# Pairwise field products: stores of 32 KB per partition from four slots, in place of 16 KB from eight

**Profiler page.** How to read it: one execution, slowest core, us unless ns; L and a number is a source line. 1 busy time by engine, 2 the same in 40 slices (tenths; PEclk the granted TensorE clock), 3 DMA queues, 4 the chain that set the end, 5 groups by cost and what they waited for, 6 DMA issues and landing times.

```text
span 1354.7 us, 5238 instructions
## 1 busy us (share of the span) xinstructions
PE 381.2 (28%) x1552; PEld 298.1 (22%) x1552; DVE 1129.5 (83%) x257; ACT 78.5 (6%) x137; POOL 0.7 (0%) x6
## 2 busy tenths in 40 slices
PE   6333322323223232232222322223222332223200
PEld 4222212212222122222222222222222222222200
DVE  7999979879798897988979789797897978979980
ACT  2100000000000000000000000000000000000000
POOL 0000000000000000000000000000000000000000
DMA  9999999999999999999999999999999999999996
GB/s 375 432 402 430 430 426 431 418 432 431 421 430 417 431 431 424 432 417 432 431 421 432 415 432 429 425 432 413 432 429 427 432 414 433 427 425 431 432 431 278
DMA packets 42968, 571.07 MB, mean 422 GB/s; under 512 B 4688, under 2 KB 5840, under 8 KB 6224
## 3 DMA queue, kind: packets, MB, share of 16 engines
q1 hardware_dynamic: 42960, 570.97, 99.6%
HBM read 34.08 MB, written 536.87 MB: 421 GB/s over the span
## 4 chain that ended last, share of the span: by engine, by line
DMA 77%; DVE 17%; issue 2%; PE 0%; SPq 0%; ACT 0%; DVEq 0%
DMA out_dram<-products 77%; DVE products L248 17%; DMA w_in<-in_L_rec_W_dram 0%; PE proj L201 0%; DVE products L246 0%; SPq L118 0%; PE t_psum L189 0%; PE w_psum L181 0%; ACT a_t L159 0%; SPq L129 0%; DVEq L233 0%; DVEq L236 0%
## 5 line engine op out<-in xcount | busy, mean ns | idle before, releaser
L248 DVE TENSOR_TENSOR products<-proj,b_in 128x4096 f32<-128x4096 f32 (+1 forms) x256 | 1127.3, 4415 | 180.3 <-DMA out_dram<-products 180.1
L201 PE MATMUL proj<-w_t,a_t 64*128 64x64 f32 x1024 | 250.7, 423 | 893.4 <-DVE products L248 889.0
L201 PEld LDWEIGHTS proj<-w_t,a_t 64*128 64x128 f32 x1024 | 227.6, 325 | 950.7 <-DVE products L248 758.4
L159 ACT COPY a_t<-t_psum 64x512 f32<-64x512 f32 x128 | 74.1, 579 | 1170.5 <-PE t_psum L189 1170.5
L189 PE MATMUL t_psum<-ident,a_in 128*64 128x128 f32 x512 | 135.7, 418 | 1.6 <-DMA a_in<-in_r_inputs_A_dram 1.6
L189 PEld LDWEIGHTS t_psum<-ident,a_in 128*64 128x64 f32 x512 | 69.0, 158 | 26.4 <-DMA a_in<-in_r_inputs_A_dram 2.0
L246 DVE TENSOR_TENSOR products<-proj,b_in 128x2048 f32<-128x2048 f32 x1 | 2.3, 2292 | 10.0 <-PE proj L201 10.0
L181 PE MATMUL w_psum<-ident,w_in 128*64 128x128 f32 x16 | 5.0, 417 | 6.8 <-DMA w_in<-in_L_rec_W_dram 6.8
L152 ACT COPY w_t<-w_psum 64x256 f32<-64x256 f32 x8 | 3.1, 384 | 25.1 <-PE w_psum L181 25.1
L181 PEld LDWEIGHTS w_psum<-ident,w_in 128*64 128x64 f32 x16 | 1.5, 142 | 7.6 <-issue 5.7
L152 ACT ACT_TABLE_LOAD x1 | 1.3, 1283 | 0.7 <-PEq L266 0.7
## 6 DMA issues: line engine op xcount, KB each, us to landing
out_dram<-products SPq DMA_DIRECT2D x255, 2048.0 KB, 34.6
a_in<-in_r_inputs_A_dram SPq DMA_DIRECT2D x15, 1024.0 KB, 36.9
b_in<-in_r_inputs_B_dram SPq DMA_DIRECT2D x15, 1024.0 KB, 39.1
out_dram<-products SPq DMA_DIRECT2D x2, 1024.0 KB, 8.3
b_in<-in_r_inputs_B_dram SPq DMA_DIRECT2D x2, 512.0 KB, 5.1
a_in<-in_r_inputs_A_dram SPq DMA_DIRECT2D x1, 896.0 KB, 10.0
w_in<-in_L_rec_W_dram SPq DMA_DIRECT2D x1, 448.0 KB, 8.3
a_in<-in_r_inputs_A_dram SPq DMA_DIRECT2D x1, 128.0 KB, 4.3
```

The costliest lines, as they stand in the source:

```text
L159: nc.scalar.copy(a_t[:, g % 2, :], t_psum[g % 2][:]).then_inc(a_copied, 1)
L201: last = nc.tensor.matmul(proj[g % PROJ_SLOTS][:, q * E:(q + 1) * E], a_t[:, g % 2, q * P:(q + 1) * P], w_t[:, g * GROUP + q, :], start=Tr ...
L248: nc.vector.tensor_tensor(o[:, r0:FIELDS], p_chunk[:, r0:FIELDS], b_all[:, r0:FIELDS], ALU.mult).then_inc(multiplied, 1)
```

**Starting point.**

| | before |
|---|---|
| time, median of 3 runs | 1358.42 us (1357.39 to 1360.64) |
| span of the profiled execution | 1354.7 us |
| VectorE busy | 1129.5 us (83%) |
| TensorE matmul busy | 381.2 us (28%) |
| ScalarE busy | 78.5 us (6%) |
| DMA, share of 16 engines' span | 99.6% |
| DMA moved | 571.07 MB, mean 422 GB/s |
| DMA packets | 42968, of them 4688 under 512 B |
| chain that ended last | DMA out_dram<-products 77%, VectorE products 17% |
| VectorE idle, ended by a store's landing | 180.1 us, 219 times |

**Computes.**

```python
# A, B: (2048, 32, 64) f32, W: (32, 64, 64) f32
proj = einsum('bfe,fde->bfd', A, W)
p = proj[:, :, None, :] * B[:, None, :, :]
return p.reshape(2048, 32 * 32, 64)        # 536.87 MB
```

**Patch.**

`FIELDS` goes from 2 to 4 and `OUT_SLOTS` from 8 to 4. A block has 8 chunks in place of 16, a chunk is a whole projection group, and the slots together keep their 128 KB per partition. All loops and waits follow from these constants. The first chunk is still split after one field, so that its second part has three fields in place of one.

```diff
-    FIELDS = 2
+    FIELDS = 4
     CHUNKS = F // FIELDS
     GROUP_CHUNKS = GROUP // FIELDS
-    OUT_SLOTS = 8
+    OUT_SLOTS = 4
     CHUNK = FIELDS * FE
```

**Effect.** The kernel now needs 0.51% less time.

The changed kernel takes 1351.62 us, median of 4 runs (1351.08 to 1351.66), against 1358.59 us for the kernel before in the same comparison. The ratio is 0.9949 (95% interval 0.9935 to 0.9963): 7.0 us faster. The profiled execution's span is 1349.1 us, 5.6 us shorter than before. The profiled execution of before was one of its quicker ones (1354.7 us; the spans of its executions lie between 1354.1 and 1358.6 us), so the two traces show a little less than the medians.

The account below looks back on a forecast made before the run. The prediction took the output transfers on the DMA engines to bound the kernel. It summed 1358.4 + 4.2 (idle start) − 1 (steady gain) = 1361.6 us and predicted 1361.5 us, range 1354 to 1365 us.

Parts of the forecast that it names:

- What bounds the kernel: Whole kernel: output transfers bind; a 2 MiB chunk takes 4.87 us to store, 4.42 us to multiply, so VectorE waits.
- Four slots in place of eight: Steady part: while VectorE refills a slot, three stores, 29 us of work, stand queued, so the queue stays fed.
- The start's loss of 4.2 us: First chunks: queue idle 2.7 us before the second store, 1.5 us before the third; 4.2 us stay to the end.
- The gain in the steady part, taken as 1 us: Steady stores: fewer, larger packets gain 1 us, taken as a tenth of the 0.5% between store-only windows.
- Completions as a part of the gain: Stores: 128 fewer mean about 2,000 fewer of 4,688 short packets; not priced apart from the 1 us gain.
- The other side: Stores: larger packets and fewer completions raise the rate 0.6%, 7.5 us, ending at 1355 us; faster by over 0.2%: 0.22.

**Why the prediction was wrong.**

The main cause of the result: the kernel is bound by its DMA engines, and each packet costs them 8 to 9 ns beside its bytes in the records' medians, and about 11 ns in the kernel's time. The change halves the number of the stores' packets (each now 32 KB in place of 16 KB), which is worth about 11 us; the later first stores give 3 to 4 us back. What is left is the 7.0 us by which the kernel became faster. Splitting each store of the changed kernel into two again took it from 1351.62 to 1362.68 us. Stores doubled by themselves, with the multiplications of before, took 1352.25 us; the same 4 MiB transfers with packets of 16 KB took 1363.44 us.

- **What bounds the kernel: right.** The prediction put DMA as the limit to the end, with VectorE waiting for slots. After the change VectorE was 18 us less busy and waited 12 us more. With 8 us of that busy time put back (stores doubled, multiplications of two fields) the time moved by 0.6 us, within the runs' spread.
- **Four slots in place of eight: right.** Three stores in the queue, 29 us of work, were to keep it from running dry. From 40 us to 20 us before the last packet the packet records show 0.7 us of idle time, against 1.2 us before.
- **The start's loss of 4.2 us: right in kind and nearly in size.** The prediction had the queue idle for 2.7 us before the second store and for 1.5 us before the third. The first chunk's rest has three fields, its store is issued at 19.31 us in place of 14.56 us, and the engines stand idle for 2.4 us between 17 and 21 us, then for 1.2 us between 26 and 31 us. The idle time of the first 40 us grew by 3.4 us in all. With the first block multiplied and stored by two fields as before the change, and the rest as changed, the kernel took 1348.71 us, 2.9 us less than the changed one, although that block has the packets of before, about a sixteenth of 11 us, 0.7 us: the start costs 3.6 us.
- **The gain in the steady part, taken as 1 us: wrong, and this is the step that failed.** It said that no row prices fewer and larger packets, and took a tenth of the 0.5% by which two store-only windows differ, a tenth that had no reason and makes 0.6 us, not 1. It is about 11 us, and this turned the forecast from 3 us slower to 7 us faster. The price could be had from the packet records of before: a packet of 8 KB took 309 ns and one of 16 KB 611 ns, so twice the one less the other leaves 7 ns free of size (most of the 8 KB packets are loads, those of 16 KB are stores). Eight packets fewer per engine, times 128 stores, are 1024, and at 7 ns already 7.2 us. The measured figure is 11.1 us (the changed kernel's stores split in two, against whole) or 11.2 us (packets of 16 KB against 32 KB in the same transfers of 4 MiB), 10.9 ns per packet, uncertain by 2 to 3 ns.
- **Completions as a part of the gain: hardly.** The prediction counted 2,000 fewer short packets. Each takes 9 ns, 128 per engine, 1.2 us of records; yet with 127 transfers more, and packets of 16 KB in both kernels, the time was no longer (1362.68 against 1363.44 us).
- **The other side.** The strongest way out was named as a store rate higher by 0.6%, 7.5 us, ending at 1355 us. It names the larger packets and the fewer completions together. The packets were the mechanism, the completions were not seen to be, and 7.5 us is two thirds of the size. Faster by over 0.2% had a chance of 0.22.

The Trainium skill's page "DMA: Bandwidth & Descriptors" gives the ports' ceiling as 435.2 GB/s ("Where 436 GB/s comes from"). The trace agrees: 611 ns less 9 ns for 16 KB is 27.2 bytes per ns and engine, 435 GB/s on 16. In the same section the Trainium skill's page says that for transfers between HBM and SBUF the HBM side, about 358 GB/s per core, binds; under "Measured" the same page of the Trainium skill has that figure for two cores streaming at once, and 425 GB/s for a load of 16 MB by one core alone. Here, with one core, the stores to HBM ran at 431 and 432 GB/s, and the measurement decides. In the section "Measured" the Trainium skill also gives about 10.5 ns per packet for a 4 KB load issued from GpSimd. That is the whole duration of a very small packet, and no run here has such a load; the nearest is the 4 B completion, which took 9 ns. Under "Why small descriptors are slow" the Trainium skill has a fixed overhead per packet, and treats it as a matter of small descriptors; here, at 16 KB, it is worth 0.8% of the time.

What stays open is how the 11 us are made up. The records balance, but over several terms. With the changed kernel's stores split in two, the packets took 14.4 us more per engine, 4.5 us more of that overlapped, and 2.1 us of idle time were added: 12.0 us, as the two spans have it. The stores' packets are 10.8 us of the 14.4, more than the 9.2 us of 1024 packets at 9 ns, because by the means, in place of the medians, two packets of 16 KB take 10.7 ns more than one of 32 KB. Most of the rest is in the loads. The packets of 8 KB took 333 ns on average in the changed kernel and in the one with doubled stores and multiplications of two fields, but 342 to 346 ns in the three kernels whose stores have packets of 16 KB, with a median of 309 ns in all five. Why loads behind larger store packets have fewer slow ones was not tried. So the 10.9 ns per packet is what a packet cost in this kernel, and not a duration that the records show.

**What to carry to other kernels.**

In a kernel whose DMA engines never rest, count packets as well as bytes: the packets of one engine times their fixed cost is a first estimate of the time they add. The size of a transfer does not set that of its packets: in transfers of 4 MiB a break in the contiguous run on the SBUF side alone brought back packets of 16 KB (40,935 in place of 24,535), and the gain was gone. A break on the HBM side was not tried. Enlarge the chunks only once the producer has a lead; where VectorE is just 10% faster than the stores (4.42 against 4.87 us), small first chunks, here one block of 16, were worth another 2.9 us.

**What was not expected of the hardware.**

A packet of 32 KB exists, took 1213 ns, and is cheaper than two of 16 KB by 9 ns in the records' medians and by about 11 ns in the time. Transfers of 4 MiB were no better than those of 2 MiB where the packets stayed at 16 KB (1363.44 against 1362.68 us). Packets overlap by about 4 ns each (9.8 us per engine over some 2,300 packets of 8 KB and more before, 5.1 us over 1,272 after), which fits the DMA share of 1.01 that the windows read.
